# Buckets padded to 32 edges and quarter sums by one matmul, in a graph network kernel

## The chip, the cores and the metric

The kernel runs on one core of one Trainium2 chip. The metric is the time of one execution in microseconds of the device. Three runs of the kernel before took 16530.06, 16543.97 and 16545.62 us; the median is 16543.97 us.

## The reference

A graph has 12500 nodes with 16 features and 400000 edges (`src`, `dst`). The first layer runs two convolutions over all edges: a small network on 48 edge features gives each edge its own weights, these multiply the features gathered at `dst`, and a segment sum by `src` adds the messages up. The second layer does the same with a fixed bilinear weight and a `silu`.

```python
w = relu(edge_attr @ w1 + b1) @ w2 + b2          # 320 weights per edge
sh1 = edge_vec / (norm(edge_vec) + 1e-12) * sqrt(3)
x = node_attr[dst]
msg_s = einsum('ei,eij->ej', x, wa); msg_v = einsum('ei,eij,ec->ejc', x, wb, sh1)
out = segment_sum(concat(msg_s, msg_v), src) / max(count, 1)   # then a batch norm
...                                              # second convolution on s0[dst], v0[dst]
m = silu(einsum('ei,ej,ijh->eh', h[col], edge_attr_8, W_msg_tp))
agg = segment_sum(m @ W_msg_lin, row)            # then an update per node
```

## The kernel before

**Buckets and slots.** The nodes form B = 100 buckets of LOCAL = 125 nodes by `src`. The kernel sorts the edges by bucket into `rec_sorted` in device memory. One tile is 128 slots. Each bucket is filled up to whole tiles (UNIT = 1) with pad records, whose node number matches nothing. Four tiles are a group (GROUP = 4), and there are G = 808 groups.

**Preparation** (L245 to L495). DVE makes a bucket number for each edge, PE counts edges of each bucket and column in a loop over the 100 buckets (L324, fed by DVE's comparison at L431 and L441 through four buffers). Between rounds of that loop DVE does other work, listed in `between`: the direction vectors `rhat` from the edge vectors (L400 to L423), and the layer norm `table_a`, `table_b`. Then DVE works out starts and ends, and where the pads go (`pad_to`, L483). POOL writes the pads with one indirect DMA per bucket (L207), 20 of them in this block, which ends only when they are issued, and 80 in the next. SP also fills the tail of `rec_sorted` from `pad`.

**Placing** (`edge_steps`, L544 on). The position of each edge comes from three matmuls (L662 to L665) into one of two PSUM banks and a predicated copy by DVE (L721), bucket by bucket, for a range of columns. The first range is placed ahead of all else; the positions of later ranges are made inside the steps (`ahead`). There are 125 steps of 25 columns. In each, SP loads edge attributes, ACT copies the small ones into `rec` (L606 to L610), PE, ACT and DVE make the hidden values in five batches (L683, L699, L618, L628, L753 to L763), and POOL scatters 25 records of 128 rows (L646). ACT starts step st only when the scatters of step st-2 have landed, and POOL starts a step when the last batch is done (L763). Ahead of the last step DVE makes the table `owner` (L733 to L738), which tells for each tile sum its bucket.

**Convolution passes** (`conv_pass`, for two layers). `walk` runs over bodies of four groups; an index such as n+3 is a group ahead of the one in hand. For group n, POOL gathers node rows of group n+3 with four indirect DMAs (L1047), as soon as ACT has copied the indices (`at`, L1076). PE transposes the hidden values of n+1 (L1112), makes weights of n (12 matmuls, L1124) and sums group n-1: one matmul per tile, `owns` (slot to local node) times `msg` (L1136). An f32 matmul stands in the trace as two instructions. DVE multiplies and reduces (L1172, L1180, L1187). ACT copies the sums out (L1063), the fields (L1073, L1076), the hidden values (L1082), and makes `owns` (L1088, L1093), in this order: sums n-2, fields n+3, hidden values n+1, `owns` n. SP writes 128 local sums per tile to `sums`.

**Totals** (class `Totals`). When 128 groups are in memory, a later stretch of bodies adds them up in slices of local nodes, 8 for the first pass, 4 for the others: SP reads a slice of 128 rows (L812), PE multiplies it by `owner` (four matmuls, L818), DVE adds (L825). The slice stands between two groups in each engine's order. `behind` does the rest after the pass (L849, L858).

**Last pass** (`pass_2`). One ring has 16 groups. In three of four groups the last tile needs no gather (its rows come from PE, L1552), so four groups take 13 gathers (L1471). ACT applies `Silu` (L1491), makes `owns` (L1521, L1535) and copies the sums (L1529); PE sums at L1568.

```python
last = nc.tensor.matmul(ps[:, 6, u * F:(u + 1) * F], owns[:, half, t, :],
                        msg[:, half, t, M - F:], start=(j == 0), stop=(j == UNIT - 1))
```

## Time and profile before

| | |
|---|---|
| median of three runs | 16543.97 us |
| the profiled execution | 16551.47 us |
| its span, first to last instruction | 16549.7 us |
| mean granted TensorE clock | 0.685 |
| PE busy | 13920.5 us, 84% |
| POOL busy | 11880.7 us, 72% |
| DVE busy | 10012.7 us, 61% |
| ACT busy | 8244.2 us, 50% |
| gathers of the two convolution passes, L1047 | 6464, 949 ns each |
| scatters of the placing, L646 | 3125, 970 ns each |
| gathers of the last pass, L1471 | 2626, 979 ns each |

The stages by time: preparation to about 301 us, placing to 4499, first convolution pass to 8577, its nodes to 8684, second pass to 12777, its nodes to 12919, last pass to 16345, its nodes to the end. Busy time counts work, not waits and not issuing. The share of an engine is an average over these stages.

### The profile page before, as it was taken

To read this page: it belongs to the slowest core of one execution; us is meant where nothing else is said; L and a number is where in the kernel's file an instruction comes from. 1 tells how busy PE (TensorE), PEld (TensorE's weight loads), DVE (VectorE), ACT (ScalarE), POOL (GpSimd) and SP (SyncE) were. 2 spreads that over 40 slices of the span, in tenths; PEclk is the share of its full clock that TensorE was granted. 3 is DMA by queue.
4 is the path that set the end of the run, shared out by engine and by line. 5 is a ranking of instruction groups with operands and counts; after the bars stand their busy time and mean duration, and the time that the engine had idled before them with its cause. 6 is when DMAs were issued, how large, how long until landed. Compare 5 with 4: busy or idle time off the path is not lost. (4 is left out here: it accounts for less than half of the span.)

```text
span 16549.7 us, 308256 instructions
## 1 busy us (share of the span) xinstructions
PE 13920.5 (84%) x82370; PEld 10561.8 (64%) x82370; DVE 10012.7 (61%) x19803; ACT 8244.2 (50%) x25009; POOL 11880.7 (72%) x12351
## 2 busy tenths in 40 slices
PE   5777777775599988988879999999998888989887
PEld 3545555555466666666656666666665778888884
DVE  7554444443466666666656666666665566666664
ACT  0222222222266666666646666666665566666662
POOL 3677777777677777777757777777775677777772
PEclk7555555555567677777766767767666788888886
DMA  1222222222233333333342333323334222222222
GB/s 44 80 82 86 86 86 86 86 86 86 69 58 77 58 77 74 62 77 71 65 69 52 63 53 63 63 53 63 60 56 53 71 71 73 73 76 73 71 73 40
DMA packets 1967872, 1144.72 MB, mean 69 GB/s; under 512 B 1669338, under 2 KB 1841860, under 8 KB 1960840
## 3 DMA queue, kind: packets, MB, share of 16 engines
q1 hardware_dynamic: 1521980, 637.15, 16.0%
q0 software_dynamic: 445680, 504.93, 15.0%
q8 instruction: 110, 1.80, 0.0%
q14 instruction: 102, 0.84, 0.0%
HBM read 748.30 MB, written 392.54 MB: 69 GB/s over the span
## 5 line engine op out<-in xcount | busy, mean ns | idle before, releaser
L1047 POOL DMA_INDIRECT xs_c<-table,at_c x6464 | 6136.3, 949 | 2134.9 <-issue 1871.5
L1124 PE MATMUL ps<-w_part_c,hid_c 97*128 97x320 bf16 x19392 | 4301.5, 393 | 577.4 <-DVE prod_c L1172 563.8
L646 POOL DMA_INDIRECT rec_sorted<-rec,to x3125 | 3032.4, 970 | 1045.4 <-issue 942.9
L1124 PEld LDWEIGHTS ps<-w_part_c,hid_c 97*128 97x128 bf16 x19392 | 2337.1, 126 | 1987.6 <-DVE prod_c L1172 644.4
L1172 DVE TENSOR_TENSOR prod_c<-ps,xs_c 128x640 f32<-128x640 f32 x3232 | 2528.7, 819 | 1622.2 <-DMA xs_c<-table,at_c 1166.1
L1471 POOL DMA_INDIRECT ys<-table,at x2626 | 2570.1, 979 | 804.4 <-issue 762.3
L1136 PEld LDWEIGHTS ps<-msg_c,owns_c 128*128 128x128 f32 x12928 | 2205.3, 252 | 453.1 <-DVE msg_c L1187 220.8
L1180 DVE TENSOR_REDUCE msg_c<-prod_c 128x40 f32<-128x640 f32 (+1 forms) x3232 | 2479.5, 809 | 0.0
L1136 PE MATMUL ps<-msg_c,owns_c 128*128 128x29 f32 (+1 forms) x12928 | 2135.6, 307 | 191.6 <-DVE msg_c L1187 124.7
L699 PE MATMUL ps<-w1s,attr_t 49*128 49x96 f32 x6250 | 1512.2, 425 | 883.2 <-ACT attr_t L618 879.5
L699 PEld LDWEIGHTS ps<-w1s,attr_t 49*128 49x128 f32 x6250 | 1363.5, 323 | 1283.2 <-ACT attr_t L618 1153.3
L1088 ACT ACTIVATE away_c<-iota_p,comp_c 128x128 f32<-128x128 f32 x6464 | 2044.1, 389 | 0.0
L1552 PE MATMUL ps<-h_parts,mask 128*128 128x208 bf16 x14544 | 1816.9, 296 | 0.9 <-DVE picked L1606 0.9
L1082 ACT ACTIVATE hid_c<-ps 96x1024 bf16<-96x1024 bf16 x1616 | 1633.0, 1011 | 181.6 <-PE ps L1112 181.1
L1073 ACT ACTIVATE comp_c<-recs_c 128x52 f32<-128x52 f32 x1616 | 399.9, 247 | 2640.2 <-DVE msg_c L1180 1252.0
L1552 PEld LDWEIGHTS ps<-h_parts,mask 128*128 128x128 bf16 x14544 | 1616.3, 118 | 113.6 <-issue 1.5
L753 DVE SCALAR_TENSOR_TENSOR rest<-ps,rec 128x240 f32<-128x240 f32 x1250 | 450.8, 402 | 1923.4 <-ACT rec L628 1923.2
L1112 PE MATMUL ps<-ident_b,recs_c 128*96 128x128 bf16 x12928 | 1294.5, 258 | 98.7 <-DMA recs_c<-rec_sorted 98.7
L628 ACT ACTIVATE rec<-ps 128x240 bf16<-128x240 f32 x1250 | 395.3, 368 | 1880.6 <-PE ps L699 1880.6
L1568 PE MATMUL ps<-msg,owns 128*128 128x16 f32 x6464 | 920.4, 276 | 371.2 <-ACT sums_sb L1529 370.6
L1568 PEld LDWEIGHTS ps<-msg,owns 128*128 128x128 f32 x6464 | 895.0, 214 | 467.4 <-issue 385.8
L1112 PEld LDWEIGHTS ps<-ident_b,recs_c 128*96 128x96 bf16 x12928 | 1088.3, 155 | 138.2 <-issue 137.8
(266 smaller groups left out, 14738.6 us busy)
## 6 DMA issues: line engine op xcount, KB each, us to landing
recs_c<-rec_sorted SPq DMA_DIRECT2D x1616, 170.0 KB
xs_c<-table,at_c POOLq DMA_INDIRECT x6464
in<-in_ea SPq DMA_DIRECT2D x125, 600.0 KB
rec_sorted<-rec,to POOLq DMA_INDIRECT x3125
part<-sums SPq DMA_DIRECT2D x48, 1024.0 KB
sums<-sums_c SPq DMA_DIRECT2D x808, 58.0 KB
part<-sums SPq DMA_DIRECT2D x48, 928.0 KB
ys<-table,at POOLq DMA_INDIRECT x2626
```

The lines of the kernel that those rows point to most:

```text
L646: nc.gpsimd.indirect_dma_start(out=rec_rows, out_offset=bass.IndirectOffsetOnAxis(ap=to[:, s, k:k + 1], axis=0), in_=rec[:, s, k, :], in_o ...
L699: last = nc.tensor.matmul(ps[:, 4 + half, t * 2 * HID:(t + 1) * 2 * HID], attr_t[:, half, t * P:(t + 1) * P], w1s[:, :, :].rearrange("k l ...
L1047: nc.gpsimd.indirect_dma_start(out=xs[:, slot, t, :], out_offset=None, in_=tab_d, in_offset=bass.IndirectOffsetOnAxis(ap=at[:, slot, t:t + ...
L1088: last = nc.scalar.activation(away[:, half, t, :], iota_p[:, :], ACT.Square, bias=comp[:, n[1], t, C_NLO:C_NLO + 1])
L1112: last = nc.tensor.transpose(ps[0:2 * HID, half, :].bitcast(BF16)[:, (2 * t + w) * P:(2 * t + w + 1) * P], recs[:, slot, t, :].bitcast(BF1 ...
L1124: last = nc.tensor.matmul(ps[:, 2 + t, 0:320], hid[:, n[1] % 2, t, part // 2, :], w_part[:, part, :], start=(part == 0), stop=(part == 2))
L1136: last = nc.tensor.matmul(ps[:, 6, u * F:(u + 1) * F], owns[:, half, t, :], msg[:, half, t, M - F:], start=(j == 0), stop=(j == UNIT - 1))
L1172: nc.vector.tensor_tensor(prod[:, q], ps[:, 2 + 2 * q:4 + 2 * q, 0:320].rearrange("p t (j i) -> p t j i", i=I), xs[:, slot, 2 * q:2 * q + ...
L1180: last = nc.vector.tensor_reduce(msg[:, half, 2 * q:2 * q + 2, 0:J], prod[:, q], AX.X, ALU.add)
L1471: nc.gpsimd.indirect_dma_start(out=ys[:, slot % Y, t, :], out_offset=None, in_=tab_d, in_offset=bass.IndirectOffsetOnAxis(ap=at[:, slot % ...
L1552: last = nc.tensor.matmul(ps_rows[:, j, :], mask[:, turn(n, ahead) % 2, k, j * P:(j + 1) * P], tab[:, part, k].rearrange("p c f -> p (c f) ...
L1568: last = nc.tensor.matmul(ps[:, 6 + slot % 2, u * NS:(u + 1) * NS], owns[:, slot % 4, t, :], msg[:, slot % 4, t, :], start=(j == 0), stop= ...
```

## The change

- Each bucket is filled up to 32 slots instead of 128 (QUARTER = 32), so a tile can hold up to four pieces of different buckets, at quarter borders. G falls from 808 to 788.
- The messages are laid out in four column blocks, one for each quarter of the partitions, zero elsewhere (`split`, and `msg` in the last pass). One matmul per tile then gives the four quarters' sums side by side, 4 F columns instead of F. ACT makes the blocks, with four copies (or four `Silu`) of 32 partitions each.
- The sums written are four times as large. A chunk of the totals is 128 tiles (32 groups) instead of 128 groups, and there are 25 chunks instead of 7, of which the last is left to `behind`. `owner` grows to four columns per chunk and is made in four rounds.
- One pad DMA serves four buckets: 25 instead of 100, all in the placing block. The tail fill goes.
- The edge vectors are loaded and normed in each placing step, five DVE operations and one Sqrt, instead of once in the preparation.
- The first range of positions uses four PSUM banks instead of two.

```diff
+def chunk_ends(groups):
+    per = P // GU
+    return list(range(groups % per or per, groups + 1, per))
...
-        bodies, chunk = -(-groups // self.size), P // self.size
-        starts = [chunk * (c + 1) + -(-8 // self.size) for c in range(groups // P)] if hook else []
+        bodies = -(-groups // self.size)
+        each = max(1, self.size // 8)
+        runs = slices // each
+        starts = [-(-end // self.size) + max(1, 8 // self.size) for end in chunk_ends(groups)[:-1]] if hook else []
...
-    units = -(-E // (P * UNIT)) + B
-    G = -(-units // (GU * RING)) * RING
+    quarters = -(-E // QUARTER) + B
+    G = -(-quarters // (4 * GU * RING)) * RING
...
-                    pool.wait_ge(fill_out, 16)
-                    pool.wait_ge(pads_placed, 1)
-                    for b in range(pads_early):
-                        write_pads(b)
...
-                    between = [directions_a, lambda: directions_b(1), lambda: directions_b(2), directions_c,
...
+                    between = [lambda: None, table_a, table_b]
...
+                            sp.wait_ge(h3_ready, (st - 1) * per)
...
+                        sp.dma_start(in3[:, s], ea3_v[:, cols, :]).then_inc(in_sem[s], 16)
...
-                        nc.scalar.activation(small[:, :, C_RHAT:C_RHAT + 3], rhat[:, cols, :], ACT.Copy)
...
+                            if k == 1:
+                                act.wait_ge(norm_asked, st + 1)
+                                nc.scalar.activation(root[:, :], norm[:, :], ACT.Sqrt).then_inc(norm_ready, 1)
...
-                    for b in range(pads_early, B):
-                        write_pads(b)
-                    pool.wait_ge(pads_out, 16 * B)
+                    pool.wait_ge(fill_ready, 2)
+                    for d in range(B // PADS):
+                        write_pads(d)
+                    pool.wait_ge(pads_out, 16 * (B // PADS))
...
+                        nc.vector.tensor_tensor(squares[:, :, :], v, v, ALU.mult).then_inc(dir_link, 1)
+                        dve.wait_ge(dir_link, 4 * st + 1)
+                        nc.vector.tensor_reduce(norm[:, :], squares[:, :, :], AX.X, ALU.add).then_inc(norm_asked, 1)
...
+                            if k == 3:
+                                direction(st, s)
...
-                         self.sums[c * P:(c + 1) * P, bass.ds(s * run, run)]).then_inc(part_in, 16)
+                         self.sums[self.tiles(c), bass.ds(4 * s * run, 4 * run)]).then_inc(part_in, 16)
...
+                if exists(n, -1, G):
+                    half = (n[1] + 1) % 2
+                    act.wait_ge(msg_ready, count(n, -1))
+                    for h in range(4):
+                        rows_of = slice(h * QUARTER, (h + 1) * QUARTER)
+                        last = nc.scalar.activation(split[rows_of, half, :, h, :], msg[rows_of, half, :, M - F:], ACT.Copy)
+                    last.then_inc(split_ready, 1)
...
-                    pe.wait_ge(msg_ready, count(n, -1))
+                    pe.wait_ge(split_ready, count(n, -1))
...
+                    for t in range(GROUP):
+                        last = nc.tensor.matmul(ps[:, 6, t * 4 * F:(t + 1) * 4 * F], owns[:, half, t, :],
+                                                split[:, half, t, :, :].rearrange("p h f -> p (h f)"), start=True, stop=True)
...
-            RING2.walk(pe, step, G, lambda c, s: add_tensor(pe, c, s), 8, totals.slices)
+            RING2.walk(pe, step, G, lambda c, s: add_tensor(pe, c, s), 4, totals.slices)
```

## Rows read from the trace of the kernel before

**Rows 1.** Stretches: us, PE, PEld, DVE, ACT, POOL busy us (instructions), clock, DMA, GB/s.

```profile
6000.00:7000.00 1000.00, 900.52 (x5652) 673.95 (x5652) 646.32 (x1005) 646.81 (x1796) 756.71 (x799) 0.72 0.36 66
...
10000.00:11000.00 1000.00, 914.00 (x5644) 684.30 (x5641) 688.08 (x1205) 640.86 (x1797) 757.09 (x798) 0.71 0.32 61
...
14000.00:15000.00 1000.00, 899.60 (x6901) 804.09 (x6900) 633.95 (x1445) 614.87 (x2334) 762.95 (x779) 0.83 0.29 74
...
5240.00:5320.00 80.00, 71.06 (x488) 50.31 (x486) 54.84 (x86) 53.05 (x149) 60.49 (x65) 0.88 0.48 106
```

**Rows 2.** The gather's line L1047: what ended POOL's idle time before it (us, times).

```profile
  issue: 1871.5, 6140
```

**Rows 3.** Timeline: start us, duration us, engine, line, operation, [idle before <- what ended it].

```profile
5242.05 5.72 PE L818 MATMUL ps<-part,owner 128*100 128x464 f32 x8
...
5248.34 1.02 ACT L1082 ACTIVATE hid_c<-ps 96x1024 bf16<-96x1024 bf16 x1 [4.67 <-PE ps L1112]
...
8545.72 0.94 POOL L1047 DMA_INDIRECT xs_c<-table,at_c  x1 [3.48 <-ACT at_c L1076]
...
6105.14 1.75 PE L1136 MATMUL ps<-msg_c,owns_c 128*128 128x29 f32 x8
...
1404.23 2.45 PE L699 MATMUL ps<-w1s,attr_t 49*128 49x96 f32 x10
...
16330.84 0.69 DVE L825 TENSOR_TENSOR tot<-tot,ps 100x512 f32<-100x512 f32 x1 [12.65 <-PE ps L818]
```

**Rows 4.** Timeline of the preparation and of the way to the first scatter.

```profile
49.05 1.36 PE L324 MATMUL ps<-eq,pick 128*100 128x448 bf16 x3 [23.59 <-DVE eq L431]
...
133.12 1.04 DVE L441 TENSOR_SCALAR eq<-bucket,iota_p 128x3125 bf16<-128x3125 bf16 x1 [0.30 <-PE ps L324]
134.46 1.03 DVE L441 TENSOR_SCALAR eq<-bucket,iota_p 128x3125 bf16<-128x3125 bf16 x1 [0.31 <-PE ps L324]
...
196.42 2.23 DVE L173 TENSOR_REDUCE lnv<-x_sb 100x125 f32<-100x2000 f32 x1
...
206.07 3.87 DVE L441 TENSOR_SCALAR eq<-bucket,iota_p 128x3125 bf16<-128x3125 bf16 x4
...
233.37 1.48 PE L328 MATMUL ps<-zb 128*100 128x448 bf16 x7
...
301.10 1.12 DVE L707 MEMSET attr_t<- 49x1280 f32 x1 [22.70 <-PEq L213]
...
401.37 0.39 ACT L606 ACTIVATE rec<-in 128x200 f32<-128x200 f32 x1 [195.03 <-DVE pos L721]
...
433.20 0.96 POOL L646 DMA_INDIRECT rec_sorted<-rec,to  x1 [30.02 <-DVE rec L763]
```

**Rows 5.** Groups of instructions by line and form: xcount | busy us, mean ns | idle before.

```profile
L721 DVE COPY_PREDICATED pos<-eq,ps 128x250 f32<-128x250 uint16 x200 | 86.7, 434 | 29.4 <-PE ps L665 26.3
...
L711 DVE TENSOR_SCALAR eq<-bucket,iota_p 128x250 bf16<-128x250 bf16 x202 | 60.2, 299 | 20.8 <-DVE pos L721 0.3
...
L738 DVE TENSOR_TENSOR owner<-owner,behind 128x2800 f32<-128x2800 f32 x1 | 3.1, 3074 | 0.0
...
L1063 ACT ACTIVATE sums_c<-ps 128x116 f32<-128x116 f32 x808 | 203.1, 251 | 52.4 <-PE ps L1136 50.1
...
L1505 ACT ACTIVATE codes<-ps 128x384 f16<-128x384 f32 x202 | 94.3, 467 | 0.5 <-PE ps L1578 0.5
```

**Rows 6.** Timeline of the placing: a late step, a steady one, the last one.

```profile
904.93 0.95 POOL L646 DMA_INDIRECT rec_sorted<-rec,to  x1 [1.79 <-DVE rec L763]
...
1139.03 0.38 ACT L606 ACTIVATE rec<-in 128x200 f32<-128x200 f32 x1 [8.82 <-DMA rec_sorted<-rec,to]
...
4431.64 0.75 DVE L763 TENSOR_TENSOR rec<-rest,rec 128x240 bf16<-128x240 f32 x2
...
4449.66 0.96 POOL L646 DMA_INDIRECT rec_sorted<-rec,to  x1 [0.30 <-issue]
```

**Rows 7.** DMA queues: packets, MB, share of 16 engines.

```profile
q1 hardware_dynamic: 1521980, 637.15, 16.0%
```

More of the change, by code:

```diff
@@ L72, in body @@
                 step((b, slot))
-                if c is not None and slot == slot_of_hook:
-                    hook(c, b - starts[c])
+                if c is not None and slot % (self.size // each) == slot_of_hook:
+                    hook(c, each * (b - starts[c]) + slot // (self.size // each))
         def loop(a, b, c=None):
@@ L86, in walk @@
             loop(done, a)
-            loop(a, a + slices, c)
-            done = a + slices
+            loop(a, a + runs, c)
+            done = a + runs
         loop(done, bodies)
         for b in range(bodies - 2, bodies + 2):
-            body(b, next((c for c, a in enumerate(starts) if a <= b < a + slices), None))
+            body(b, next((c for c, a in enumerate(starts) if a <= b < a + runs), None))
 RING4 = Ring(RING)
@@ L382, in _ @@
                     nc.vector.tensor_copy(ident_b[:, :], ident[:, :])
+                    for k in range(1, PADS):
+                        of = order[k * P // PADS:(k + 1) * P // PADS, :]
+                        nc.vector.tensor_scalar(of, of, float(-k * P // PADS), None, ALU.add)
                     dve.wait_ge(rows_bc, 1)
@@ new lines, in _ @@
+                    compare(0, 0, 0)
+                    compare(0, 1, 1)
+                    w = chunks[0]
+                    with dve.Fori(0, B // 4) as i:
+                        for s in range(4):
+                            b = 4 * i + s
+                            dve.wait_ge(copied, b)
+                            compare(0, b + 2, (s + 2) % 4)
+                            dve.wait_ge(table_ready, b + 1)
+                            dve.sem_inc(dve_turn, 1)
+                            nc.vector.copy_predicated(pos[:, 0:w], eq[:, s, 0:w].bitcast(U16),
+                                                      ps[:, BANKS[s], 0:w]).then_inc(copied, 1)
@@ L745, in step @@
                     def step(pair, s, n, within):
+                        st = 2 * pair + s
+                        length(pair, s)
                         for k in range(per):
@@ L833, in behind @@
         nc, sh, F, lc, run, slices = self.nc, self.sh, self.F, self.lc, self.run, self.slices
-        done = sh.G // P
-        R = sh.G - done * P
-        part = sbp(f"last{self.tag}", [R, slices, lc, GU, F], F32)
+        last = len(self.ends) - 1
+        part = sbp(f"last{self.tag}", [P, slices, lc, 4, F], F32)
         last_in = [semp(f"last_in{self.tag}{s}") for s in range(slices)]
@@ L841, in sync @@
             for s in range(slices):
-                sp.dma_start(part[:, s].rearrange("k l u f -> k (l u f)"),
-                             self.sums[done * P:, s * run:(s + 1) * run]).then_inc(last_in[s], 16)
+                sp.dma_start(part[:, s].rearrange("t l h f -> t (l h f)"),
+                             self.sums[self.tiles(last), 4 * s * run:4 * (s + 1) * run]).then_inc(last_in[s], 16)
         def tensor(pe):
@@ L847, in tensor @@
                 pe.wait_ge(last_in[s], 16)
-                for u in range(GU):
-                    last = nc.tensor.matmul(ps_of(sh, s, lc * F), sh.owner[0:R, done * GU + u, :], part[:, s, :, u, :],
-                                            start=(u == 0), stop=(u == GU - 1))
-                last.then_inc(last_summed, 1)
+                for h in range(4):
+                    both = nc.tensor.matmul(ps_of(sh, s, run), sh.owner[:, 4 * last + h, :], part[:, s, :, h, :],
+                                            start=(h == 0), stop=(h == 3))
+                both.then_inc(last_summed, 1)
             pe.wait_ge(tot_ready, slices)
@@ L1490, in step @@
                         act.wait_ge(summed, count(n, -5))
-                    nc.scalar.activation(msg[:, moved(n, -1)[1] % 4], pre[:, moved(n, -1)[1]], ACT.Silu,
-                                         scale=float(NS * 8) ** -0.5).then_inc(msg_ready, 1)
+                    for h in range(4):
+                        rows_of = slice(h * QUARTER, (h + 1) * QUARTER)
+                        last = nc.scalar.activation(msg[rows_of, moved(n, -1)[1] % 4, :, h, :], pre[rows_of, moved(n, -1)[1]],
+                                                    ACT.Silu, scale=float(NS * 8) ** -0.5)
+                    last.then_inc(msg_ready, 1)
                 if n[1] % 4 == 2:
@@ L1655, in step @@
                     last.then_inc(mask_ready, 1)
-            RING2.walk(dve, step, G, lambda c, s: add_vector(dve, c, s), 15, totals.slices)
+            RING2.walk(dve, step, G, lambda c, s: add_vector(dve, c, s), 7, totals.slices)
 def nodes_2(nc, sh, totals, w_lin_t, w_upd, w_out, out):
```

257 lines of the change are left out of this document (131 added, 126 removed).

## The prediction

> **What bounds the kernel now.** I read the busy time by stretches first, because one average over the span hides that the kernel has four long stages: the placing of the edges, two convolution passes and the second layer's pass. In each pass POOL starts the gathers at a fixed beat, whatever the other engines do. In the first convolution pass it makes 799 in 1000 us, in the second 798, in the last pass 779 [rows 1]: 1.252, 1.253 and 1.284 us each. The second view is the gather's own line: 6140 of the 6464 gathers began after "issue", that is, about 0.3 us after the one before, with nothing to wait for [rows 2]. So POOL bounds the passes. A convolution group of 512 slots takes 4 gathers, 5.01 us; four groups of the last pass take 13 gathers, 16.7 us.
>
> How much room have the others? From the same rows, per group of the first pass: PE 0.90 x 5.01 = 4.51 us, ACT 0.647 x 5.01 = 3.24 us, at a granted clock of 0.72, a mix of the two levels of 1.2 and 2.4 GHz. The third view is the timeline around a totals slice, the 8 matmuls of L818 that stand in PE's order between two groups. At the low level they took 5.72 us, and ACT then sat idle for 4.67 us because the transposes behind them were late [rows 3]. Yet in the 80 us around it, which hold four slices, POOL made 65 gathers [rows 1], its usual beat. The buffers cover such a stall. Only once, when the slice also waited for its data, did POOL wait 3.48 us for a row of indices [rows 3].
>
> **The change part by part**, against the profiled execution's 16551.5 us (span 16549.7).
>
> Groups. Padding each bucket to 32 edges gives ceil((12500 + 100)/64) x 4 = 788 groups instead of 808. That is 80 gathers less in each convolution pass, 80 x 1.252 = 100 us twice, and 65 less in the last one, 65 x 1.284 = 83 us: **-284 us**. These gathers are on the path.
>
> Preparation. The counting loop runs from 49.1 to 233.4 us. Where no other DVE work is between, it goes at 1.34 us per bucket, set by PE [rows 4]. The direction work leaves it. 100 x 1.34 = 134 us remain, plus what the layer norm costs, which holds DVE from 196.4 to 206.1, 9.7 us, of which the four buffers cover 5.4: 139 us, **-45 us** (bounds -40 and -50). After its last preparation work DVE is idle 22.70 us before it starts the next block [rows 4]; what runs then is POOL's first pad DMAs, which the block waits for and which move. I leave 3 us: **-20 us** (bounds -10 and -22). The first 100 positions take from 301.1 to 401.4 [rows 4]. With four PSUM banks instead of two, DVE is the limit: a copy of 0.43 us, about 0.2 of the comparison's 0.30 [rows 5], and 0.15 between them, together 0.78: **-20 us** (bounds 0 and -30). The 25 pad DMAs now lie under these positions: at the 1.3 us of a scatter they need 33 us, and even at 4 us each they would end with the 78 us of the positions.
>
> Placing. The first scatter stands at 433.2, behind a chain of 32 us [rows 4]. In the steady steps ACT waits 8.82 us for the scatters of two steps before [rows 6], so a step can grow by some microseconds for nothing. The new length and direction work is five small DVE operations and one Sqrt, less one copy on ACT. Steps 0 to 19, which carry the wide positions, and 120 to 123 have no such room: POOL waits in them for DVE's last subtraction, 1.79 us at 904.9 [rows 6]. There I charge 1.1 us for each of 24 steps: **+26 us** (bounds 0 and 36). SP's new wait for h3_ready holds back only the loads of the next step, which are one step early. The owner table grows from three operations on 2800 elements to twelve on 2500: (12 x 2.75) - (3 x 3.07) = 24 us more DVE work [rows 5] ahead of the last step. Its last subtraction starts at 4431.6 and its scatters at 4449.7 [rows 6], which covers 17: **+7 us** (bounds 0 and 16).
>
> Passes, ACT. Four copies of 32 partitions x 116 elements for each group: at most 0.25 us each, as for the 116-element copy, and 0.15 if only starts count. I take 0.19. The sums copy goes from 116 to 464 elements; 268 elements more cost 0.216 us between two rows [rows 5], so 348 cost 0.28. ACT's 3.24 becomes 3.24 + 0.76 + 0.28 = 4.28 us (4.5 at most), under 5.01. In the second pass, 0.641 x 5.01 = 3.21 + 0.60 + 0.16 = 3.97; in the last, 0.615 x 4.17 = 2.57 + 0.45 + 0.16 = 3.2 of 4.17. POOL's `at` copy stands behind the new copies, but three groups ahead of use. Cost nothing, hidden by POOL.
>
> Passes, PE. The sums matmul streams 116 or 64 columns instead of 29 or 16. Eight instructions with 29 columns took 1.75 us, 0.22 each; ten of the placing with 96 columns and weights as wide took 2.45, also 0.22 to 0.25 [rows 3]. The weight load sets the beat, so the columns are nearly free. What does cost is the number of slices: 24 chunks of 8 slices, one in every body of four groups, where 48 slices stood before in 202 bodies. Each is 3.3 us at the high level (5.72 at the low). In the second pass it is one in every second body, in the last two in 16 groups instead of about half of one. Those 80 us with a slice in each body are thus a sample of the coming first pass: PE busy 71 of 80 us, clock 0.88 instead of 0.72, POOL at its beat [rows 1]. Nothing, hidden by POOL (bounds 0 and 30 us for single stalls as the 3.48).
>
> DMA. The sums' DMA has 512 rows instead of 128, the slice reads come four times as often. A packet of SP's queue took 0.160 x 16 x 16550/1521980 = 28 ns [rows 7]; 384 more are 0.67 us of 16 engines per group, 0.13 of the time. The sample's DMA share of 0.48 [rows 1] becomes about 0.62. No bound. (The Trainium skill, page "DMA: Bandwidth & Descriptors", Specifications, speaks against such writes: transfers under 512 B are not at line rate, since the DMA engine reads before it modifies. If it doubled the price of these packets, the share would be about 0.8 and the sum the same.)
>
> Ends. Two slices of the first pass now lie behind its last real body, and one more in the last pass. At the end of the last pass DVE waits 12.65 us from slice to slice [rows 3]: **+20 us** (25 less some overlap; bounds 5 and 28) and **+12 us** (bounds 0 and 25). The last chunk has 128 rows instead of 40 with as many matmuls, its reads beside them: **+6 us** for three (bounds 0 and 40).
>
> Sum: -284 - 45 - 20 - 20 + 26 + 7 + 20 + 12 + 6 = -298. 16551.5 - 298 = 16253.5; the median of the runs shown is 7.5 us below the profiled execution, so **16246 us**. With every bound on the dear side it comes to 16385, on the cheap side to 16163.
>
> **The rivals.**
> A. Forecast: POOL stays the bound.
> B. ACT falls behind in the first pass. With four groups at 4.28 us ACT has 20.0 - 17.1 = 2.9 us left per body, and a slice at the low level stalls it by 4.67. That every second slice of the sample was quick speaks against it (half of 4.67 is 2.3), a margin of 0.6 us speaks for it. If three of four are slow, 0.6 us are lost in each of 197 bodies: +118, 16365; if all are, 1.8 x 197 = 350. I price it at 16400, with all it adds to the second pass.
> C. Slower: PE becomes the bound because its clock stays where it is. A body of the first pass is then 4 x 4.51 + 4.5 = 22.5 us against 20.0, from the point where the sum passes 20.0: 2.5 x 197 = 492 us. In the second pass 4 x 0.914 x 5.01 + 0.5 x 5 = 20.8, 0.8 x 197 = 158; in the last, 8 groups 0.90 x 33.4 + 4.5 = 34.6 against 33.4, 118 us. Together 768 - 298: 17020. For it: PE is busy 90% already. Against: the sample, where PE had more work, was less often idle, and had a clock of 0.88. The Trainium skill ("TensorE: Matmul & The Clock Gate", What's actually happening) says that the low clock is the idle state and that activity lifts it; by that rule, the trace agrees, extra PE work pays for part of itself.
> D. Prices of both kinds cancel the gain: B in full and the dear bounds, about 16550.
>
> **How the numbers follow.** A 0.66, B 0.20, C 0.08, D 0.06. The time is A's, 16246. A's own range is 16163 to 16385. For 8 in 10 I take in most of B, and leave out the cheapest corner of A: 16180 to 16450. About 0.2% (33 us) can be told from no change here. Faster: A, B and a little of D, 0.87; within 0.2%: 0.04; slower: C and the rest of D, 0.09.
>
> **What would show it.** Right: about 799 and 779 gathers in 1000 us in the middle of the passes, and still "issue" ahead of them; a clock near 0.85 in the first pass; ACT busy near 0.85 there; the first scatter near 349 us; POOL gaps of about 3 us in steps 10 to 19; a gap near 7 us before the last placing step. Wrong: gathers that wait for ACT's `at` in the middle of a pass (B, or C if ACT waits for the transposes there); a sums matmul clearly above 0.22 us at the low level; POOL waiting for the pads' landing ahead of the first scatter.

## The result and the profile after

The kernel after takes 16150.7 us against 16544.5 in the same set of runs: ratio 0.9764, 95% interval 0.9747 to 0.9781. That is 394 us less where 298 were forecast, and 29 us below the low end of the range. The profiled execution spans 16149.8 us, 400 less than before, and all that follows splits these 400.

The kernel after, from the page: busy time, clock row, SP's DMA queue. Then its groups of POOL, by form.

```profile
PE 12957.1 (80%) x82984; PEld 9551.7 (59%) x82984; DVE 10067.8 (62%) x20382; ACT 10750.7 (67%) x33121; POOL 11570.8 (72%) x12053
...
PEclk7555555555589999999997888888888799999997
...
q1 hardware_dynamic: 2453260, 1214.16, 29.4%
```

```profile
L1078 POOL DMA_INDIRECT xs_c<-table,at_c x6304 | 5974.7, 948 | 2061.9 <-issue 1757.9 <-ACT at_c L1114 233.3 <-DVE prod_c L1209 70.8
L635 POOL DMA_INDIRECT rec_sorted<-rec,to x3125 | 3053.7, 977 | 1119.8 <-issue 934.5 <-DVE rec L786 185.3
L1510 POOL DMA_INDIRECT ys<-table,at x2561 | 2485.9, 971 | 786.2 <-issue 689.7 <-ACT at L1525 59.7 <-DVE prod L1671 36.9
```

POOL is still what bounds the passes: 1757.9 us of the idle time of L1078 is "issue". ACT went from 50% to 67%. The same stretches as in [rows 1], in the kernel after:

```profile
6000.00:7000.00 1000.00, 805.00 (x5991) 574.77 (x5990) 675.34 (x1049) 922.73 (x2598) 756.53 (x799) 0.98 0.62 142
10000.00:11000.00 1000.00, 850.96 (x5795) 603.48 (x5794) 694.40 (x1222) 858.43 (x2593) 756.77 (x799) 0.86 0.46 100
14000.00:15000.00 1000.00, 889.92 (x7097) 773.25 (x7097) 641.01 (x1476) 845.94 (x3071) 760.32 (x787) 0.91 0.48 122
```

799 gathers in 1000 us, 799, and 787 instead of 779. The DMA share of the first pass is 0.62, the value worked out beforehand. The clock is 0.98 where 0.72 stood. What was not expected is ACT: 922.7 of 1000 us busy, where about 850 were forecast.

The way to the first scatter in the kernel after (timeline), to be read against [rows 4]:

```profile
199.44 1.16 DVE L420 COPY f<-ps 100x448 f32<-100x448 f32 x2 [5.52 <-PE ps L328]
...
244.09 1.12 DVE L696 MEMSET attr_t<- 49x1280 f32 x1 [0.82 <-PEq L221]
...
324.66 0.38 ACT L592 ACTIVATE rec<-in 128x200 f32<-128x200 f32 x1 [218.39 <-DVE pos L743]
...
358.67 0.96 POOL L635 DMA_INDIRECT rec_sorted<-rec,to  x1 [81.94 <-DVE rec L786]
```

With these and the starts of each pass's first and last gather, the 400 us fall into terms (they add up to that within a microsecond). "Forecast" is the prediction's own sum. A step here runs from its first scatter to the next step's, so that the waits ahead of the steps 120 to 123 stand in 119 to 122.

| term | forecast | measured |
|---|---|---|
| counting loop (ends 199.4, was 234.9) | -45 | -35.4 |
| wait for the pads (22.70 to 0.82) | -20 | -21.9 |
| first 100 positions (100.3 to 80.6) | -20 | -19.7 |
| last position to first scatter | 0 | +2.2 |
| steps 0 to 19 | +22 | +12.2 |
| steps 20 to 118 | 0 | +13.0 |
| steps 119 to 122 | +4 | +6.0 |
| step 123, beside the owner table | +7 | +12.7 |
| first pass, first to last gather (4055.7 to 3948.4) | -100 | -107.3 |
| its end, to the next pass's gather (128.9 to 121.3) | +22 | -7.6 |
| second pass (4067.1 to 3946.9) | -100 | -120.2 |
| its end (167.9 to 146.2) | +2 | -21.7 |
| last pass (3368.9 to 3266.1) | -83 | -102.8 |
| its end (261.7 to 251.6) | +14 | -10.1 |

Preparation and placing together gave 21 us less than forecast, the three passes 47 more, and their three ends 77 more. So the ends are the first thing to explain: 38 us of cost were forecast there, and 39 us of gain came. All these are of one profiled execution of each kernel.

### The profile page after: what moved, and what is told of

Same layout as the page of the kernel before. It is cut to its first block and busy times, and to the rows that moved or that the text cites. A ratio compares the mean times of both kernels' runs of the same rounds, so it can differ in the third digit from the quotient of the medians.

```text
span 16149.8 us, 320356 instructions
## 1 busy us (share of the span) xinstructions
PE 12957.1 (80%) x82984; PEld 9551.7 (59%) x82984; DVE 10067.8 (62%) x20382; ACT 10750.7 (67%) x33121; POOL 11570.8 (72%) x12053
## 3 DMA queue, kind: packets, MB, share of 16 engines
q1 hardware_dynamic: 2453260, 1214.16, 29.4%
q0 software_dynamic: 435680, 498.85, 13.9%
## 5 line engine op out<-in xcount | busy, mean ns | idle before, releaser
L1078 POOL DMA_INDIRECT xs_c<-table,at_c x6304 | 5974.7, 948 | 2061.9 <-issue 1757.9
L1162 PE MATMUL ps<-w_part_c,hid_c 97*128 97x320 bf16 x18912 | 3178.9, 323 | 104.4 <-DVE prod_c L1209 100.0
L1172 PE MATMUL ps<-split_c,owns_c 128*128 128x116 f32 (+1 forms) x12608 | 1890.2, 298 | 1240.5 <-ACT split_c L1101 1233.0
L1172 PEld LDWEIGHTS ps<-split_c,owns_c 128*128 128x128 f32 x12608 | 1693.2, 208 | 1669.3 <-ACT split_c L1101 1639.5
L1162 PEld LDWEIGHTS ps<-w_part_c,hid_c 97*128 97x128 bf16 x18912 | 1901.2, 105 | 915.9 <-DVE prod_c L1209 122.1
L1101 ACT ACTIVATE split_c<-msg_c 32x116 f32<-32x116 f32 (+1 forms) x6304 | 1731.4, 275 | 573.5 <-DVE msg_c L1217 324.8
L1595 PE MATMUL ps<-h_parts,mask 128*128 128x208 bf16 x14184 | 1503.1, 268 | 0.9 <-DVE picked L1648 0.7
L847 PE MATMUL ps<-part,owner 128*100 128x512 f32 (+2 forms) x3072 | 1465.9, 624 | 24.8 <-DMA part<-sums 24.8
L1595 PEld LDWEIGHTS ps<-h_parts,mask 128*128 128x128 bf16 x14184 | 1387.6, 106 | 44.4 <-issue 1.8
L1609 PE MATMUL ps<-msg,owns 128*128 128x64 f32 x6304 | 906.3, 291 | 371.8 <-ACT sums_sb L1571 360.8
L1150 PE MATMUL ps<-ident_b,recs_c 128*96 128x128 bf16 x12608 | 1031.4, 229 | 88.0 <-DMA recs_c<-rec_sorted 88.0
```

Of the source, the lines that this page charges most:

```text
L1078: nc.gpsimd.indirect_dma_start(out=xs[:, slot, t, :], out_offset=None, in_=tab_d, in_offset=bass.IndirectOffsetOnAxis(ap=at[:, slot, t:t + ...
L1101: last = nc.scalar.activation(split[rows_of, half, :, h, :], msg[rows_of, half, :, M - F:], ACT.Copy)
L1162: last = nc.tensor.matmul(ps[:, 2 + t, 0:320], hid[:, n[1] % 2, t, part // 2, :], w_part[:, part, :], start=(part == 0), stop=(part == 2))
L1172: last = nc.tensor.matmul(ps[:, 6, t * 4 * F:(t + 1) * 4 * F], owns[:, half, t, :], split[:, half, t, :, :].rearrange("p h f -> p (h f)"), ...
L1595: last = nc.tensor.matmul(ps_rows[:, j, :], mask[:, turn(n, ahead) % 2, k, j * P:(j + 1) * P], tab[:, part, k].rearrange("p c f -> p (c f) ...
L1609: last = nc.tensor.matmul(ps[:, 6 + slot % 2, t * 4 * NS:(t + 1) * 4 * NS], owns[:, slot % 4, t, :], msg[:, slot % 4, t, :, :].rearrange(" ...
```

## The experiments

Two theories stand against each other. **One:** the forecast's mechanism is whole, and the surplus is something in the diff that it left unpriced: which row a pad gathers, or how many rows the last chunk has. **Two:** the passes themselves got cheaper, since PE, ACT or SP work in another rhythm. Two side questions: how near came the rivals B and C, and what does the placing pay for.

**1. The kernel before with the pads' gathers spread.** The diff has a line that the prediction passed over: a pad record's node number becomes 97 x its partition.

```diff
-nc.gpsimd.memset(pad[:, :, SMALL + C_NLO:SMALL + C_NLO + 1], 1.0).then_inc(fill_ready, 1)
+nc.gpsimd.memset(pad[:, :, SMALL + C_NLO:SMALL + C_NLO + 1], 1.0)
+nc.gpsimd.iota(pad[:, 0, SMALL + C_DST:SMALL + C_DST + 1], pattern=[[0, 1]], base=0,
+               channel_multiplier=N // P, ...).then_inc(fill_ready, 1)
```

> The kernel before, with one edit: a pad record's node number is 97 x its partition instead of 0, so that a gather of pads reads 128 rows of the table and not one row 128 times (13,696 of the slots are pads there, nearly all in the last 27 groups of each pass). Theory 1 (one row read again and again holds up the DMA engines, so that at the end of a pass the record reads and the rows of indices come late and POOL waits): the gaps at the end of the first and the second pass go; the last 5% of the gathers of the second pass come at 1.254 us each instead of 1.347, of the first at 1.254 instead of 1.279: 162 x (0.093 + 0.025) = 19 us less. Theory 2 (the slow end belongs to the ring's last bodies or to the many pads as such, whatever they read): nothing changes, the last 5% stays at 1.347 and 1.279. Either way the rest of the program is unchanged.

Measured: 16461.9 us against 16544.8, 83 us less for that one line. The last 70 us of the second pass, first the kernel before, then this one (columns as in [rows 1]; the last two are the DMA share and GB/s):

```profile
12680.00:12750.00 70.00, 55.62 (x279) 41.71 (x277) 33.54 (x60) 33.85 (x95) 41.71 (x45) 0.52 0.93 33
```

```profile
12625.00:12695.00 70.00, 60.76 (x412) 46.05 (x412) 50.07 (x88) 48.32 (x134) 52.94 (x57) 0.77 0.27 49
```

Before, the 16 DMA engines were 93% busy and moved 33 GB/s; with the spread 27% and 49. In that stretch SP's queue shows it too, in the kernel before (timeline; the second number is how long SP needed to hand over the DMA):

```profile
12693.01 0.38 SPq L1019 DMA_DIRECT2D recs_c<-rec_sorted  x1
...
12707.43 3.24 SPq L1019 DMA_DIRECT2D recs_c<-rec_sorted  x1
...
12714.99 5.29 SPq L1019 DMA_DIRECT2D recs_c<-rec_sorted  x1
...
12720.83 0.25 ACT L1073 ACTIVATE comp_c<-recs_c 128x52 f32<-128x52 f32 x1 [7.76 <-DMA recs_c<-rec_sorted]
```

The records come late, ACT waits 7.76 us, and POOL then waits for its indices. With the spread SP needs 0.38 us again. The same stands at the end of the first pass of the kernel before, just ahead of the 3.48 us for which POOL waits in [rows 3]:

```profile
8544.56 0.25 ACT L1073 ACTIVATE comp_c<-recs_c 128x52 f32<-128x52 f32 x1 [7.55 <-DMA recs_c<-rec_sorted]
```

In the two passes of the kernel before, seven gathers waited more than 0.4 us. All seven lie in the last 5% of their pass, and together they waited 19 us beyond the usual 0.3. With the spread there is none. The last 5% of the gathers went from 1.279 and 1.347 us to 1.250, which is 161 x (0.029 + 0.097) = 20 us where 19 were expected. The ends of the passes shrank as well, which was not expected: 128.9 to 121.5, 167.9 to 154.7, 261.7 to 240.1, 42 us in all. In the last pass the reason can be read: before, the DMA engines were 92% busy in the last 60 us of its gathers and the last sums were written 30.5 us after the last gather; with the spread it was 29% and 8.9 us. Theory one holds for these 62 us. The other 25 are a base beat (the mean time from one gather to the next) of 1.2503 us instead of 1.2540 in the middle of both passes, 6464 x 0.0037 = 24, on which see run 5. This beat also differs between kernels whose passes are the same, so that these 24 us come from the spread is not shown. The last pass's gathers themselves stayed (3368.9 to 3365.9).

**2. Two banks again for the first positions**, in the kernel after.

```diff
-with pe.Fori(0, B // 4) as i:
-    for s in range(4):
-        position(0, 4 * i + s, s, BANKS[s])
+with pe.Fori(0, B // 2) as i:
+    for s in range(2):
+        position(0, 2 * i + s, s, 6 + s)
```

> The kernel after, with the first 100 positions on two PSUM banks and two comparison buffers again, as before the change. It prices the term 'four banks: -20 us' by itself. By the prediction: the first scatter comes 20 us later than the 358.7 us of the kernel after, near 379. If PE or something other than the banks sets the beat of the positions, it moves by under 5 us. Nothing behind the first scatter changes.

```profile
377.30 0.96 POOL L635 DMA_INDIRECT rec_sorted<-rec,to  x1 [99.54 <-DVE rec L779]
```

First scatter at 377.3 instead of 358.7: 18.6 us. The term stands. The whole run was 16220.8 us, 70 longer; most of the rest is a slower beat of the gathers, of which more under 5.

**3. Squares on ACT**, in the kernel after.

```diff
-nc.vector.tensor_tensor(squares[:, :, :], v, v, ALU.mult).then_inc(dir_link, 1)
+nc.scalar.activation(squares[:, :, :], in3[:, s], ACT.Square).then_inc(squared, 1)
```

> The kernel after, with the squares of the edge vectors made on ACT (Square) instead of DVE (tensor_tensor of two f32 operands in SBUF). In the kernel after, POOL's scatters of the steady placing steps (1300 to 4140 us) last 972 ns on average, before the change 966; a least-squares fit of a scatter's extra time on what DVE runs beside it puts 0.63 us per us on the squares and nothing on the reciprocal, the scale or the reduction. Theory 1 (that instruction holds up POOL's making of descriptors): the squares' share goes, 89 steps x 0.11 us = about 10 us less between the first and the last scatter. Theory 2 (the scatters are longer because of the DMA load or because of all the new DVE work): the scatters' mean stays, and the time from first to last scatter changes by less than 3 us.

Measured: the scatters of the steps 20 to 118 took 3175.1 us, not fewer than the 3159.6 of the kernel after but more, 978 ns each. Neither theory holds: the squares' share didn't go, and the time moved by more than 3 us. The slower base beat of which run 5 tells doesn't explain it, since runs 2 and 4 have that beat too and took 3159.2 and 3157.9 us here. Why squares on ACT cost some 16 us is open. The fit that had pointed at the squares gave their share to other DVE lines here; such a fit only tells what happens to coincide.

**4. The owner table in 8 operations**, in the kernel after.

```diff
-nc.vector.tensor_tensor(owner[:, of, :], units_of, starts, ALU.is_ge)
-nc.vector.tensor_tensor(behind[:, :, :], ends, units_of, ALU.is_gt).then_inc(behind_ready, 1)
+nc.vector.tensor_tensor(behind[:, :, :], units_of, span[:, 0:B + 1]..., ALU.is_ge).then_inc(behind_ready, 1)
 dve.wait_ge(behind_ready, k + 1)
-nc.vector.tensor_tensor(owner[:, of, :], owner[:, of, :], behind[:, :, :], ALU.mult)
+nc.vector.tensor_tensor(owner[:, of, :], behind[:, :, 0:B], behind[:, :, 1:B + 1], ALU.subtract)
```

> The kernel after, with the owner table made by 8 DVE operations on some 2500 elements instead of 12 (one comparison against 101 bucket starts, then the difference of neighbours; the same table). Prediction's step: the table costs what its chain sticks out behind POOL's work, a wait ahead of the last step; the trace shows no such wait (the last step follows after 0.3 us), so by that theory nothing changes. Theory of a shared resource: POOL's 25 scatters beside the table last 1698 ns on average instead of 960, about 0.6 us lost per us of table, so 4 x 2.76 x 0.6 = 6.6 us less between the start of step 123 and the last scatter (50.1 us becomes about 43.5).

The table and the scatters beside it, in the kernel after (timeline of DVE, then of POOL):

```profile
4376.21 2.76 DVE L725 TENSOR_TENSOR owner<-unit_no,span 128x2500 f32<-128x2500 f32 x1
4378.90 2.75 DVE L727 TENSOR_TENSOR behind<-span,unit_no 128x2500 f32<-128x2500 f32 x1
4381.68 2.76 DVE L730 TENSOR_TENSOR owner<-owner,behind 128x2500 f32<-128x2500 f32 x1
```

```profile
4380.11 2.37 POOL L635 DMA_INDIRECT rec_sorted<-rec,to  x1 [0.30 <-issue]
4382.78 2.50 POOL L635 DMA_INDIRECT rec_sorted<-rec,to  x1 [0.30 <-issue]
4385.59 2.49 POOL L635 DMA_INDIRECT rec_sorted<-rec,to  x1 [0.30 <-issue]
```

The scatters need 2.4 to 2.5 us instead of 0.96 and go in step with DVE's instructions, one for one. With 8 operations step 123 took 44.6 us instead of 50.1, 5.5 less where 6.6 were expected, and in run 12 again 44.5. The theory that the table costs only a wait is out: there was none to begin with. The whole run took 16198.5 us, longer than the kernel after, for the slower beat of which run 5 tells. (The Trainium skill, "SBUF — State Buffer", Who interferes with whom, says that a tensor_tensor with both inputs in SBUF contends with GpSimd's reads. By that rule, the trace agrees for the table's long instructions. The Trainium skill says in the same section that a probe didn't show tensor_tensor stalling a DMA. Here the issue of an indirect DMA did take 2.5 us instead of 0.96 beside it, and the measurement decides.)

**5. The kernel after again, unchanged.**

> The kernel after, unchanged, beside the three others of this group. In its first profile a gather of the convolution passes came every 1.2526 us; in three kernels that differ from it only ahead of these passes the gathers came every 1.2584 us (954 ns busy instead of 948), 6304 x 0.0058 = 37 us in all, which no edit there explains. Theory 1 (the beat belongs to the execution or the chip, not to the kernel): here it is again different from 1.2526, or differs between this kernel and its neighbours without order. Theory 2 (it belongs to the build of each kernel): 1.2526 again, 16150 us.

Median of five: 16150.6 us (16137.2 to 16161.7), ratio 0.9764 (0.9751 to 0.9777), the first result again. But its profiled execution has a gather every 1.2504 us where the first had 1.2526. Over all runs of the study but 9 and 10 the middle of the convolution passes goes at 1.2503 to 1.2540 us per gather, and in the runs 2, 3 and 4 at 1.2583 to 1.2591, while run 1, made on the same chip right before them, had 1.2503. Run 12, which has run 4's table, has 1.2507, so that table is not the cause. What sets this beat was not found. All timed runs of the kernel before lie between 16530.1 and 16546.8 us, and the five here within 25 us, so within one kernel the beat can account for 17 to 25 us at most. It is worth up to 6304 x 0.008 = 50 us, so single runs are compared here by stages and not by their totals.

**6. All four records of a pad row spread**, in the kernel after (three in four of its pads still gather row 0).

```diff
-nc.gpsimd.iota(pad[:, 0, SMALL + C_DST:SMALL + C_DST + 1], pattern=[[0, 1]], base=0,
+nc.gpsimd.iota(pad[:, :, SMALL + C_DST:SMALL + C_DST + 1], pattern=[[24, PADS], [0, 1]], base=0,
```

> The kernel after, with the node numbers of all four records of a pad row spread (97 x partition + 24 x slot) instead of only the first record's; three of four pads still gather row 0 in the kernel after. Theory that repeated reads of one row cost time: before the change 13,696 pads cost some 80 us in all, here 2592 would be spread, at most a fifth: 5 to 15 us less than the kernel after, all of it behind the last gathers of the passes. Theory that it takes a run of groups that hold nothing but pads: only 7 groups do so, and the time is within 5 us of the kernel after.

Median 16142.1 us, ratio 0.9758 (0.9744 to 0.9771): 8 us less than run 5, where 5 to 15 were expected. The intervals overlap, so no gain is shown. The ends are where they should be, 121.4, 145.5 and 248.7 us against 121.9, 148.1 and 251.6 in run 5.

**7. All pads on row 0 again**, in the kernel after.

```diff
-channel_multiplier=N // P, allow_small_or_imprecise_dtypes=True).then_inc(fill_ready, 1)
+channel_multiplier=0, allow_small_or_imprecise_dtypes=True).then_inc(fill_ready, 1)
```

> The kernel after, with every pad's node number 0 again. It asks how much of the gain is the spread itself and how much is that there are 3456 pads instead of 13,696. By the repeated-row theory the last 7 groups of each pass gather one row: the work behind the last gather ends later than in the kernel after, by under 10 us a pass, and the beat of the gathers stays even to the end, since 7 groups are about what the buffers hold. If the number of pads didn't matter, all of the 80 us that the spread gave in the kernel before would come back.

16165.9 us, the ends 121.4, 151.6 and 251.0, the beat even to the last gather (1.2535 us in the last 5% of the first pass, 1.2532 in the second). So with 3456 pads the hot row costs 3 to 5 us in one place, and with 13,696 it cost some 60: the change would have won most of this by its smaller number of pads, without the new line.

**8. The last chunk with 40 rows**, in the kernel after.

```diff
-sh.owner[:, 4 * last + h, :], part[:, s, :, h, :],
+sh.owner[0:40, 4 * last + h, :], part[0:40, s, :, h, :],
```

> The kernel after, with the matmuls over the last chunk of tile sums reading 40 of its 128 rows, as many as before the change, with the same number of matmuls and columns (so it leaves out 88 of the last chunk's tiles: the output lacks their edges). The prediction charged the 128 rows at nothing or more (+6 us for three), but in the trace these 64 matmuls of the first pass took 26.9 us instead of 49.8, at a granted clock of up to 1.0 instead of 0.50. Theory 1 (what the last chunk holds sets whether the clock rises): 49.8 us again, and 27.6 for the 32 of the second and of the last pass, instead of 16 to 17: 23 + 11 + 11 = 45 us slower than the kernel after. Theory 2 (the clock is high because of the slices just before): 27 us as in the kernel after, no change.

The 64 matmuls behind the first pass, in the kernel before, the kernel after, and here (timeline of PE):

```profile
8577.23 49.81 PE L849 MATMUL ps<-last,owner 40*100 40x464 f32 x64 [6.69 <-DMA last<-sums]
```

```profile
8454.47 26.87 PE L877 MATMUL ps<-last,owner 128*100 128x464 f32 x64 [5.65 <-DMA last<-sums]
```

```profile
8447.52 49.81 PE L877 MATMUL ps<-last,owner 40*100 40x464 f32 x64 [5.54 <-DMA last<-sums]
```

49.81 us to the digit, at a granted clock of 0.50 throughout in both, and 27.6 twice behind the other passes. The ends grew from 121.3, 146.2 and 251.6 us to 144.8, 158.3 and 265.5, 49 us in all (45 expected), the run took 16202.8. Same matmuls, same columns, same order. The granted clock behind the last pass, first the kernel before with 40 rows, then the kernel after in two halves (windows; the clock is the third number from the end):

```profile
16347.00:16375.00 28.00, 27.38 (x32) 9.01 (x32) 2.06 (x3) 0.00 (x0) 0.00 (x0) 0.50 0.17 33
```

```profile
15961.00:15970.00 9.00, 8.51 (x14) 3.19 (x15) 0.69 (x1) 0.00 (x0) 0.00 (x0) 0.66 0.84 344
15970.00:15979.00 9.00, 8.26 (x20) 2.95 (x18) 2.07 (x3) 0.00 (x0) 0.00 (x0) 1.00 0.00 0
```

With 40 rows it stays at the low level, with 128 it is at the high one from the middle on. It is not the slices just before, which are the same here. Why the rows matter is not settled by this run: with fewer rows go fewer partitions, and other values too. The prediction read more rows as more cost; they were a gain of 49 us.

**9. Two more ACT copies per group**, in the kernel after.

```diff
+if h < 2:
+    nc.scalar.activation(again[rows_of, half, :, h, :], msg[rows_of, half, :, M - F:], ACT.Copy)
 last = nc.scalar.activation(split[rows_of, half, :, h, :], msg[rows_of, half, :, M - F:], ACT.Copy)
```

> The kernel after, with two more ACT copies of 32 partitions in each group of both convolution passes (the first two quarters of the messages once more, into a buffer that nobody reads). It measures how near rival B, ACT falling behind, came. In the first pass of the kernel after ACT goes from one group's 'hid' to the next in 4.67 us where it waits for nothing, against POOL's 5.01, and a copy of 32 x 116 takes 0.31 of it: 4.67 + 0.62 = 5.29, over 5.01, so 788 x 0.28 = 220 us longer, with ACT's index rows as what POOL waits for. In the second pass a group costs ACT about 4.30 and a 32 x 64 copy 0.25: 4.8, under 5.01, nothing. Should POOL's beat hold in both (the copies fill waits that ACT has anyway), the margin was far wider than the prediction took it.

Median 16376.0 us, ratio 0.9901 (0.9886 to 0.9916). The same first two stretches here:

```profile
6000.00:7000.00 1000.00, 828.78 (x5724) 592.07 (x5723) 654.26 (x1003) 952.55 (x2861) 724.28 (x764) 0.92 0.60 136
10000.00:11000.00 1000.00, 868.49 (x5782) 618.99 (x5781) 694.38 (x1221) 911.41 (x2990) 756.79 (x799) 0.83 0.45 100
```

764 gathers in 1000 us in the first pass, 799 in the second, as expected on both sides of the threshold. The first pass went from 3948.4 to 4127.9 us, 180 longer (220 expected), 5.25 us per group. Take off the 0.61 of the two copies, and a group costs ACT 4.64 in the kernel after, 0.37 under POOL's 5.01. POOL waited there mostly for DVE's prod (169.6 us) and less for the indices (31.1), so the lateness came by a chain: PE waited 637.7 us for ACT's splits, and DVE 1356.0 for PE's weights. The second pass took 3961.1 us instead of 3946.9. The last pass, untouched, took 3295.8 us instead of 3266.1 (3296.9 in run 11): open, as below.

**10. Each totals slice multiplied twice**, in the kernel after.

```diff
-for h in range(4):
+for h in (0, 1, 2, 3, 0, 1, 2, 3):
```

> The kernel after, with the matmuls of each totals slice in the passes made twice (16 for 8, the second set adds nothing new: same sums). It tests rival C and what extra PE work costs. By busy time alone PE has room in the first pass: 4.03 us per group of 5.01 at a granted clock of 0.98, plus 3.3 us for each four groups, 4.85 in all: no change in any pass. By ACT's stall behind a slice it has not: in a body of 20.0 us ACT has 20.0 - 4 x 4.67 = 1.3 us to spare, 3.3 us more of slice ahead of its transposes use 2 us beyond that: up to 197 x 2 = 390 us in the first pass; nothing in the second (a slice in every second body, 0.7 us to spare per group) and the last.

Median 17070.2 us, ratio 1.0318 (1.0303 to 1.0334), the dearest of all.

```profile
6000.00:7000.00 1000.00, 832.23 (x5643) 557.62 (x5644) 600.10 (x927) 817.74 (x2292) 668.05 (x706) 1.00 0.56 125
10000.00:11000.00 1000.00, 854.10 (x5785) 590.56 (x5786) 668.58 (x1179) 824.78 (x2506) 730.07 (x771) 0.91 0.44 95
```

PE is 83% busy at a clock of 1.00, ACT 82%, POOL 67%: no engine is full, and 706 gathers come instead of 799. A gather comes every 1.4215 us, a body of 16 takes 22.74 us instead of 20.04. Busy shares are out as a measure. With ACT's own 4 x 4.64 = 18.6 (run 9), a slice of 2 x 3.3 us leaves a stall of 4.2. If the stall grows one for one with the slice, one of 3.3 leaves 0.9: 19.5 of 20.04. By this estimate the first pass of the kernel after has at most 0.6 us per body to spare, 3%. The second pass and the last lost 163 and 225 us as well, where nothing was expected. That the slice's length, in one piece, was hidden only just there too is the likely reading, but it wasn't taken apart; some 30 us of the last pass come in the runs 9 and 11 as well, with nothing changed in it.

**11. No normalising in the placing**, in the kernel after.

```diff
-length(pair, s)
 ...
-if k == 3:
-    direction(st, s)
+nc.scalar.activation(small[:, :, C_RHAT:C_RHAT + 3], in3[:, s], ACT.Copy)
```

> The kernel after, without the normalising of the edge vectors in the placing steps: ACT copies the raw vector into the record (so it leaves out the division by the length), and the five DVE operations and the Sqrt of each step are gone. It prices the moved work by itself. The prediction charged 1.1 us for each of 24 chain-bound steps (26 us) and nothing for the other 101. By that, the steps 0 to 19 shrink from 685 us to about 663, and 20 to 118 (3153 to 3160 us) stay. If DVE's work beside the scatters also slows POOL, 20 to 118 go back to the 3146 us of before.

The steps 0 to 19 took 687.2 us (685.2 in the kernel after, 673.0 before), 20 to 118 took 3153.4 (3152.8 and 3159.6 in two executions of the kernel after, 3146.6 before), 119 to 122 took 158.8 (165.4; 159.4 before). So the moved work costs 6.6 us, in the last wide steps, where DVE bounds; the steps 0 to 19, charged 22 us for it, don't feel it. Their 12 us more than before remain without it, and are open.

**12. Runs 4 and 6 together.**

> The kernel after with both things that the runs point to: all four records of a pad row spread over the table's rows (6 to 8 us in its own run, not resolved there), and the owner table in 8 operations instead of 12 (5.5 us less in the step beside it). Expected 12 to 15 us under the kernel after, near 16137. It also asks whether the slower gathers (1.2584 us) of the run with the 8-operation table belong to that code: if so the gain is eaten by 6304 x 0.006 = 37 us and it comes out near 16175.

Median 16132.5 us (16121.5 to 16136.4), ratio 0.9750 (0.9737 to 0.9764). All its five runs lie below all runs of the kernel after (16137.2 to 16161.7 in run 5). The medians lie 18 us apart, a little more than the 12 to 15 expected, but on different chips and with overlapping intervals. By stages, 5.6 us are the table (44.5 against 50.1); the ends give 0.3, 4.1 and 3.3 us. It is the lowest time of the study, and that it beats the kernel after by 0.1% is likely, not shown.

## Why the prediction was right or wrong

The 16150.7 us lie below the range, and also below 16163, the sum with every bound on the cheap side. So no size within its bounds could have given the time: gains were missing from the sum. Two steps failed above all. The line that says which row a pad gathers was put at nothing (62 us in run 1), and the 128 rows of the last chunk were put at a cost that couldn't become a gain (-49 us in run 8).

**Right: the bound and the groups.** POOL's beat set all three passes, and 80, 80 and 65 fewer gathers gave their 284 us. Rival A is what happened; its signs came, 799 gathers and "issue" before them.

**Right in size:** the wait for the pads (-21.9 for -20), the positions (-19.7 for -20, and 18.6 in run 2), the DMA share (0.62 for 0.62). A packet of SP's queue came out at 0.294 x 16 x 16150/2453260 = 31 ns, against 28 before. The 931,280 packets that came on top thus took 36 ns each, long reads of slices among them, so the small rows weren't charged double. The eight instructions of a group's sums matmul took 2.05 us at the low level in the first pass, for 1.75 with a quarter of the columns: nearly free, as the prediction had it.

**Wrong, unpriced: what a pad gathers.** The line with the node numbers got no cost and no gain in the prediction. Run 1 gives it 62 us in the kernel before: 20 in the slow last gathers, 42 at the ends. The rows were there: the slow end of the passes is in the trace of before (run 1), but [rows 1] were taken from the middle of each stage, and the flat price per gather, 1.252 us, hid that the groups removed were the dearest. One of these rows was even quoted: the wait of 3.48 us at 8545.72, read as a slice that also waits for its data, stands behind a record read for which ACT had waited 7.55 us (run 1). Within "Groups", the removed ones cost more than the mean. Run 7 adds that most of this gain comes from the smaller number of pads: with all pads on row 0 again the kernel after lost 3 to 5 us there.

**Wrong in sign: "The last chunk has 128 rows instead of 40", +6 us** with bounds 0 to 40. It was -49 (run 8). The bound of 0 excluded a gain, and no row gave a reason for it: the term counted matmuls and reads and left out the clock.

**Ends.** The tail slices did cost about what they were given, only that nobody sees it in the sums: first pass -7.6 = -7.4 (run 1) - 23.5 (run 8) + 23 left, forecast 22 with the nodes' part; second pass -21.7 = -13.2 - 12.1 + 4 left, forecast 2; last pass -10.1 = -21.6 - 13.9 + 25 left, forecast +12, bound 25. The split of the last pass is rough: in the runs 2, 3, 4, 9 and 11, with no edit there, its end took 242 to 244 us instead of 251.6. Behind the last pass DVE waits as [rows 3] had it, now twice:

```profile
15920.41 0.69 DVE L854 TENSOR_TENSOR tot<-tot,ps 100x512 f32<-100x512 f32 x1 [13.31 <-PE ps L847]
15933.85 0.69 DVE L854 TENSOR_TENSOR tot<-tot,ps 100x512 f32<-100x512 f32 x1 [12.75 <-PE ps L847]
```

**Counting loop, -35.4 for -45.** The loop starts as before and lasts 150 us. The term took one interval of layer norm; DVE held the loop up in two (L183 to L188 at 96.4 and L192 to L194 at 148.5), 16 us over the 134 and not 5.

**Placing.** The +26 for 24 chain-bound steps measured 18 (12.2 + 6.0), within the bounds, but not for the reason given: run 11 puts 6.6 on the moved work. The steady steps, held to be free behind ACT's 8.82 us wait, cost 6 to 13 us; run 11 shows the same 3153, so these too are not the direction's. The owner table's +7 measured +12.7, and not as the wait that the step named: the last step starts 0.3 us after the one before, where a gap near 7 us was forecast. Runs 4 and 12 show that DVE holds POOL up in the scatters beside the table.

**ACT's price.** The step's 4.28 us per group, "4.5 at most", measured 4.64. The mis-sized term is the copy of 32 x 116 elements, 0.19 in the sum. By form, in the first pass of the kernel after:

```profile
L1101 ACT ACTIVATE split_c<-msg_c 32x116 f32<-32x116 f32 x800 | 237.9, 297 | 54.8 <-DVE msg_c L1224 47.9
...
L1094 ACT ACTIVATE sums_c<-ps 128x464 f32<-128x464 f32 x200 | 107.9, 540 | 0.0
```

Four of them back to back stand 1.23 us apart from first start to last end in the timeline, 0.31 each: 0.47 us more per group than taken, and over the 0.25 given as the most. The row it was taken from, [rows 5], is a copy out of PSUM (251 ns). Copies out of SBUF take 248 ns for 52 elements on 128 partitions, and 252 and 297 ns for 64 and 116 on 32. That points to the source and not to the partitions, though no run takes them apart. The sums copy was right (0.25 + 0.28 = 0.53 against 0.54). "Hidden by POOL" held, with 0.37 us per group to spare instead of 0.73, and run 10 shows how thin: 3.3 us more PE work per body cost 2.7. Rivals B and C didn't come. The likely reason is the clock, 0.98 in the first pass where the sample of [rows 1] had shown 0.88: a slice mostly took 3.3 us and not 5.7. At 5.7 the stall by the arithmetic of run 10 would be 3.3 us and the body 18.6 + 3.3 = 21.9, over 20.04. That figure was worked out, not run.

**Open.** The last pass's gathers went from 1.283 to 1.276 us, 19 us, which neither the spread (run 1: 3 us) nor anything else tried explains; in runs 9 and 11 they stood at 1.287 and 1.288. The base beat of the gathers differs by 0.6% between runs; 1.2526 us in the kernel after against 1.2540 before are 9 us of the gain that nothing explains. The 12 us of the steps 0 to 19 are open too.

## What to carry to other kernels

Price a removed unit by what the removed ones cost, not by the mean of the middle of a stage: read the last 5% of each loop as well. Filler data is part of the design: gathers of padding should go to different rows. And where a chain of engines feeds the bounding one, room is the chain's period against the bound, in the longest piece of work that stands in an engine's order, not a busy share: three engines at 67 to 83% lost 13% of the first pass.

## What the hardware showed that was not expected

- 128-row gathers that all read one table row kept the DMA engines 93% busy at 33 GB/s; with spread rows 27% at 49 GB/s in the same stretch, and SP's hand-over of a DMA went from 5.29 back to 0.38 us.
- The same 64 f32 matmuls took 49.81 us with 40 rows and 26.87 with 128.
- POOL's scatter beside a DVE tensor_tensor of 2500 f32 elements, both inputs in SBUF, took 2.4 to 2.5 us instead of 0.96. The 75-element squares of the same kind couldn't be shown to cost anything.
- With more PE work the granted clock was higher: 0.72 before and 0.98 after in the first pass, 1.00 with the doubled slices.
